# Experts chosen in the router's own step, and GpSimd's additions and scatters taken in turn, in a fused cross-attention and mixture-of-experts kernel

### Which function is being tuned?

```
x = x + tanh(g_xattn) * attention(context, layernorm(x))
x = x + tanh(g_ffn)   * experts(layernorm(x))
attention(c, q): Q = c wq^T, K = q wk^T, V = q wv^T; softmax(Q K^T) V       (one head, 256 wide)
experts(x):  scores = x Wg^T over 8 experts; each token keeps its two best experts
             y_e = W3_e (silu(W1_e x) * (W2_e x)),  hidden width 704
             out = sum over the two chosen experts of score_e * y_e
```

### Which lines change?

Six edits, in DVE's and POOL's lists alone. PE and ACT have the same instructions in the same order as before.

- `choose(m)` stands in the router's own step, behind `maxima` and ahead of `residual`; before it opened the next step.
- `second_moments` of the sequence routed in step `n+1` stands near the beginning of step `n` (for sequences 0 and 1 still at its end), and `deviations(n)` makes its rstd with the one of the first moments, so one step earlier. In the pairs both are moved ahead likewise.
- `full_pairs` stands at the end of step 13.
- POOL scatters a sequence one step earlier, and in the pairs its additions and scatters stand in turn: one addition, four scatters, one addition. The wait for the stores of x (`s_x2st`) stands behind the scatter of sequence 9 and the next two powers.
- In pair 6 `slots(15)` stands ahead of `pads`, and `other_slots` follows at once, ahead of `combined(6)`; before it stood behind `low(6)`.
- The plan of the later slots has one column for each slot (31) and not for each tile (55); the second tile's row is found by an addition.

```diff
-    LATE = 2 * LATE_PAIRS + SINGLES
+    LATE = LATE_PAIRS + SINGLES
...
             for n in range(-1, B):
-                deviations(n)
-                if n - 2 in AT_STEP:
-                    scatter(AT_STEP[n - 2])
+                if live(n + 1):
+                    deviations(n)
                 if n in AT_STEP:
                     low_rows(AT_STEP[n])
-            scatter(IN_STEPS - 2)
+                if n - 1 in AT_STEP:
+                    scatter(AT_STEP[n - 1])
             second_deviations(IN_STEPS)
-            for k in range(2):
-                pool.wait_ge(s_x2st[k], 16 * (B // 2))
...
             for i in range(SLOTS + 1):
+                if i == 0:
+                    scatter(IN_STEPS - 1)
+                if i + 1 in AT_PAIR:
+                    second_deviations(AT_PAIR[i + 1])
+                if i == len(AT_PAIR):
+                    scatter(B - 1)
+                if i == 1:
+                    for k in range(2):
+                        pool.wait_ge(s_x2st[k], 16 * (B // 2))
                 if i >= 2 and pair(i - 2):
                     add_rows(i - 2, 1)
-                if i == 0:
-                    scatter(IN_STEPS - 1)
-                if i - 1 in AT_PAIR:
+                if i in range(1, len(AT_PAIR)):
                     scatter(AT_PAIR[i - 1])
+                if i >= 1:
+                    add_rows(i - 1, 0)
                 if i in AT_PAIR:
                     low_rows(AT_PAIR[i])
-                if i + 1 in AT_PAIR and i >= 0:
-                    second_deviations(AT_PAIR[i + 1])
-                if i >= 1:
-                    add_rows(i - 1, 0)
...
-                if n - 1 in AT_STEP:
-                    choose(AT_STEP[n - 1])
                 if live(n + 2):
                     first_moments(n + 2)
+                if n + 1 in AT_STEP and AT_STEP[n + 1] < n - 1:
+                    second_moments(AT_STEP[n + 1])
...
-                if n == COUNT_STEP:
-                    full_pairs()
+                if n in AT_STEP:
+                    choose(AT_STEP[n])
...
                 if live(n - 1):
                     residual(n - 1)
-                if n + 1 in AT_STEP:
+                if n + 1 in AT_STEP and AT_STEP[n + 1] == n - 1:
                     second_moments(AT_STEP[n + 1])
...
+                if n == COUNT_STEP:
+                    full_pairs()
...
                 if chosen:
                     choose(AT_PAIR[at - 1])
+                if at + 1 in AT_PAIR and at >= 0:
+                    second_moments(AT_PAIR[at + 1])
                 if at in AT_PAIR:
                     high_rows(AT_PAIR[at])
...
                             dve.wait_ge(s_cnt, 2)
+                        slots(AT_PAIR[at - 1])
+                        if AT_PAIR[at - 1] == B - 1:
                             pads()
-                        slots(AT_PAIR[at - 1])
-                    if at + 1 in AT_PAIR:
-                        second_moments(AT_PAIR[at + 1])
+                            other_slots()
                     combined(i, expert[u])
                     low(i, k)
-                    if chosen and AT_PAIR[at - 1] == B - 1:
-                        other_slots()
```

85 lines of the change are left out of this document (41 added, 44 removed).

### Where does the old version spend its time?

One profiled execution on the slowest core, in us unless ns is written; L12 is line 12 of the kernel. 1 busy time (PEld: TensorE's weight loads), 2 busy tenths in 40 slices (PEclk: granted clock), 3 DMA queues, 4 the chain that ended last, 5 costly groups with the idle time before them and its releaser, 6 DMA issues.

```text
span 625.0 us, 14783 instructions
## 1 busy us (share of the span) xinstructions
PE 581.5 (93%) x4765; PEld 510.1 (82%) x4765; DVE 315.8 (51%) x859; ACT 329.6 (53%) x473; POOL 271.7 (43%) x245
## 2 busy tenths in 40 slices
PE   5998899889799799995999999999999999999995
PEld 4787787778687699984898998988989989888783
DVE  2688776787674675575333343343333433433331
ACT  3887887688583445441444454344444543444441
POOL 3155756474743676764223323333233233333322
PEclk9999998899799799997999999999999999999998
DMA  7576768665422233353232232322322323222312
GB/s 251 166 233 195 216 198 266 199 190 189 149 89 89 64 90 74 78 145 70 45 62 38 46 61 45 58 41 45 62 38 52 56 44 59 40 36 44 61 28 25
DMA packets 52371, 61.50 MB, mean 98 GB/s; under 512 B 7632, under 2 KB 46160, under 8 KB 52304
## 3 DMA queue, kind: packets, MB, share of 16 engines
q1 hardware_dynamic: 34656, 38.15, 20.3%
q0 software_dynamic: 13296, 18.23, 16.7%
q10 hardware_dynamic: 4352, 4.20, 2.0%
HBM read 36.90 MB, written 23.66 MB: 97 GB/s over the span
## 4 chain that ended last, share of the span: by engine, by line
PE 78%; DVE 10%; ACT 4%; issue 3%; POOL 2%; DMA 1%; POOLq 0%; SPq 0%; DVEq 0%; ACTq 0%
PE psum L928 34%; PE psum L957 20%; PE psum L803 12%; PE psum L937 4%; PE psum L857 2%; PE psum L841 2%; PE psum L796 2%; DVE w_lo L1068 1%; DVE w_lo L1061 1%; PE psum L946 1%; ACT w_hi L664 1%; DVE xa L1139 1%; DMA out<-xa 1%; DVE stats L1147 1%; ACT arena L659 1%
## 5 line engine op out<-in xcount | busy, mean ns | idle before, releaser
L603 POOL DMA_INDIRECT out<-w_in,id_s x71 | 127.0, 1789 | 243.3 <-ACT w_in L751 133.7
L928 PE MATMUL psum<-arena,w_hi 128*128 128x256 f16 x1408 | 213.4, 275 | 0.5 <-DVE xa L1139 0.4
L928 PEld LDWEIGHTS psum<-arena,w_hi 128*128 x1408 | 138.0, 99 | 17.8 <-issue 1.0
L928 PE MATMUL psum<-arena,w_lo 128*128 128x256 f16 x704 | 135.4, 274 | 0.0
L683 ACT ACTIVATE arena<-psum 128x1024 f16<-128x1024 f16 (+1 forms) x39 | 36.9, 946 | 99.5 <-PE psum L857 99.5
L569 POOL DMA_INDIRECT rows_by_expert<-xn2r,slot_i x64 | 68.4, 1069 | 34.0 <-issue 17.7
L1350 DVE SCALAR_TENSOR_TENSOR arena<-psum,h_unit,arena 128x1280 f32<-128x1280 f32 x32 | 49.5, 1548 | 57.4 <-PE psum L928 57.4
L928 PEld LDWEIGHTS psum<-arena,w_lo 128*128 x704 | 69.3, 98 | 8.5
L803 PE MATMUL psum<-arena 128*128 128x256 f32 x256 | 67.4, 412 | 1.1 <-ACT arena L633 0.9
L727 ACT ACTIVATE arena<-psum,w_unscale 64x256 f32<-64x256 f32 x32 | 15.0, 468 | 94.5 <-PE psum L928 88.5
L957 PE MATMUL psum<-w_hi,arena 128*128 x396 | 56.5, 277 | 2.2 <-DVE arena L1367 2.2
(11 more groups left out here) (180 smaller groups left out, 898.4 us busy)
## 6 DMA issues: line engine op xcount, KB each, us to landing
xa<-rows_by_expert SPq DMA_DIRECT2D x71, 136.0 KB
w_in<-in_W1T SPq DMA_DIRECT2D x8, 704.0 KB
w_in<-in_W3T SPq DMA_DIRECT2D x8, 640.0 KB
w_in<-in_W2T SPq DMA_DIRECT2D x8, 640.0 KB
arena<-in_ctxT SPq DMA_DIRECT2D x16, 256.0 KB, 6.3
xa<-in_x SPq DMA_DIRECT2D x16, 256.0 KB, 6.5
out<-xa ACTq DMA_DIRECT2D x16, 256.0 KB
out<-w_in,id_s POOLq DMA_INDIRECT x71, 4.4
```

What stands on the lines that cost most here:

```text
L603: pool.indirect_dma_start(out=out[:, :], out_offset=bass.IndirectOffsetOnAxis(ap=id_s[:, t8:t8 + 1], axis=0), in_=y_s[:, t8 % 4, :], in_of ...
L928: ins = pe.matmul(flat_ps[:, j * N2:(j + 1) * N2], w12[w_part][:, c, bass.ds(e * (2 * H) + j * P, P)], xg_t[:, k, x_part, c, :], start=(q ...
```

### How fast was the old version?

| what | us |
|---|---|
| time, median of 3 runs | 623.44 (622.62 to 624.33) |
| the profiled execution, its own time | 626.7 |
| its span in the profile | 625.0 |
| PE busy in the span | 581.5 (93%) |
| DVE, ACT, POOL busy | 315.8, 329.6, 271.7 |
| mean granted clock of PE | 0.974 of full speed |

### What did the forecast say?

PE was taken to bound the kernel, so only its waits and low-clock stretches before about 293 us could be won. 7.9 + 6.6 + 2.2 = 16.7 off 626.7, less 3.3, gave 606.7 us; range 600.5 to 613.

### Did it help?

Faster: a run takes 2.6% less time than it did.

| | before | changed |
|---|---|---|
| median | 623.58 (622.62 to 624.33, 4 runs) | 607.37 (605.06 to 610.01, 4 runs) |
| ratio to before, 95% interval | | 0.9742 (0.970 to 0.9785) |
| profiled execution; its span | 626.7; 625.0 | 606.95; 605.1 |
| PE idle in the span (span less PE busy) | 43.5 | 31.8 |
| mean granted clock; span times what it lacks | 0.974; 16.3 us | 0.993; 4.2 us |

A forecast was written before the change was run, and what follows sets the result against it.

The forecast's parts named there:

- The steps, 7.9: Router steps: `weight_sum` no longer waits for a `choose` that opens the step; 4.52 + 1.8 + 0.85 + 0.75 = 7.9 us gained.
- Steps 4 and 10: In these steps the `choose` gap is traded for a smaller wait for halves at `rank`: 0.85 and 1.8 us gained.
- Steps 6 and 12: `weight_sum` waits of 2.30 and 2.22 us for `choose` in these steps go whole: 4.52 gained.
- Step 3: A small wait of `weight_sum` for `choose` here goes whole: 0.60 us gained.
- steps 8 and 14: Routers here wait for halves, not `choose`; both waits (1.34 and 3.03 us) were let stand, within 0.3.
- From the profile to the median: Whole kernel: profiled 626.7 less 16.7 is 610.0, less its 3.3 us above the median gives 606.7.
- Pair 1, 6.6: At `router(11)`: the 3.58 us gap and 3.4 of low clock behind it go, less 0.4 for moved second moments.
- Pairs 6 to 8, 2.2: Earlier plan removes pair 8's 7.28 us wait for rows; a new 3.3 wait plus 3.3 low clock comes in pair 7.
- Rival 1: Moved `choose` stretches beside GpSimd's work: up to 8.4 us lost in the steps, 614.6, or 610.7 if half do; 17%.
- Rival 2: No low clock behind pair 7's wait (3.3 us), and waits of steps 8 and 14 shrink or cost less: 601.8; 18%.
- Rival 3: Sequence 15's scatter or the plan's new place holds pair 8's rows: 2 to 7 us more, 609 to 614; 5%.
- Rival 4: Low parts end later, so weight loads come late: up to 2.8 us waited in each of ten steps, 634.7; 3%.

The follow-up runs named there:

- e5: The changed kernel itself run again, unaltered, as a control: 608.00 us (604.04 to 613.99).
- e4: The changed kernel with `choose` back at the start of the next step: 611.73 us, ratio 0.9796 to the kernel before.
- e1: The changed kernel with GpSimd's wait for the stores of x back ahead of the scatter of sequence 9: 610.83 us, ratio 0.9768 to the kernel before.
- e9: The changed kernel with x-store wait ahead of sequence 9's scatter, `choose` in the next step and the plan behind pair 6's low part: 617.87 us, ratio 0.9921.
- e12: The changed kernel with GpSimd subtracting one more half of the rows into a spare tile ahead of each `low_rows` of the pairs: 615.74 us, one run.
- e11: The changed kernel with `combined(6)` ahead of the plan, `full_pairs` behind step 14's `choose`, and context loads issued ahead of the weights' loads: 609.38 us, ratio 0.9791.

### Why was the prediction right, point by point?

- **The bound.** Right: 275 us from pair 9 on are PE alone as before, and all of the gain lies ahead of 283 us but for 1 us of clock at the very end.
- **The steps, 7.9.** 9.1 by step 15 and 8.3 at pair 0, so the sum is right, but it is a sum of errors in both directions. Steps 4 and 10 went as worked out: halves late by 0.6 (forecast 0.4), `rank` waits 0.9 (1.2). Steps 6 and 12 gave 1.2 and 1.0 in place of 2.3 and 2.2. The sentence that failed is "PE's later instructions waited for nothing, so both gaps go whole": once PE came earlier, the routers of 6 and 12 waited 0.43 and 0.46 for halves and the weight sums behind them 0.57 and 0.31 for the squares. Step 3 gave nothing either (0.48 for halves): DVE's `shift`, ahead of these halves, was held by GpSimd's low rows, 1.02 us for 0.13, and without that the halves would have been there before the router asked (an estimate from these rows: 44.94 less 0.89 is 44.05, and the router asked at 44.86). What made good for it are steps 8 and 14, "I let both waits stand": the waits did shrink by 0.5 and 0.4 only, but the low clock behind them did not come (step 8) or was shorter (step 14), 2.5 and 2.3 in all. The two are not alike. Behind step 8's wait of 1.34 the clock was 0.76 for 7 us in the kernel before, which I had not looked at; behind the 0.82 to 0.84 that are left it is 1.00 in all ten traces that have this wait. Step 14's part is chance: with the same wait the clock fell in six traces of eight (e5).
- **From the profile to the median.** Here luck helped. I took the 3.3 us by which the profiled execution lay above its median off the forecast as well, as if the change left them alone. The profiled executions differ by 19.75 where I had 16.7, so that step was 3 us short; but the excess of the one of before was in part low clock that the change removes, and the medians differ by 16.2. The two errors cancel.
- **What the choose is worth.** By e4, 4 us of it, not the 7.9 of which I made it the cause.
- **Pair 1, 6.6.** 7.2 in the profile: the gap of 3.58 gone and full clock behind it. e1 gives 3.20 of wait back, e9 1.25, and e1's ratio moves by 1.6 to 3.2 us: the 3.58 and the clock's 3.4 are what they cost in the profiled execution of before, not what they cost always.
- **Pairs 6 to 8, 2.2.** 3.3. The wait of 3.3 in pair 7 is 3.81, and the plan ended at 261.8, 8.8 after `slots(15)` began (8.3 forecast: 268.5 to 276.8). The clock fell behind it as assumed, but I had priced that at 3.3 us, and it is 1.7 (0.76 over the 7 us behind the wait): 1.6 less, with 0.5 more of wait, makes the 2.2 a 3.3. The rows were released by the zero rows, 1.35 us after the plan; I had not named these as late.
- **Rival 1** (a stretched `choose`): in the ten of the steps two rows are held a little, `hot` in steps 8 and 14, 0.44 and 0.27 us for 0.19. One stretches in pair 6 (`hot`, 2.23), where DVE has the slack. Its mechanism is real (e12), and it did cost in the steps, but at `shift` in step 3 and not at `choose`; `nbias` is held for 1.06 and 1.10 us in two more steps.
- **Rival 2** (the clock holds): in part. It held in step 8; in pair 7 it fell, for half the price.
- **Rival 3** (the end of the plan costs more): no, PE waits for no rows at pair 8.
- **Rival 4** (the weights late): the loads land 4.8 to 5.4 us after their issue (median; the earlier trace rows bounded it by 6.5 and 10.4, and so the lower bound was no bound), and no step waits 2.8 us for them (2.62 at most, in e12; e11's order of loads apart, 2.69). But PE's wait for the squares is the one that grew as others went: 1.2 us before, 1.2 and 1.4 in e9 and e4, which have `choose` back, and 2.3 to 7.2 in the others, e11 apart.

### What carries over to other kernels?

When a wait is removed, follow the engine to its next two waits: here half of what two steps gave was waited for again within a step. Price the wait from the trace and the slow clock behind it apart: PE's waits of 0.8 us and more for DVE repeat here to 0.1 us, those that hang on the landing of a DMA differ by 2 us between executions, and the slow clock may or may not come. When the profiled run is above its median, ask whether the change removes just that excess before taking it off a second time. Before a load is issued earlier, look up what frees its buffer, not only how busy the DMA engines are.

### What did the runs show of the hardware?

- The clock behind a gap differs from execution to execution: behind the same wait of 2.58 to 2.64 us it fell in six traces of eight, among them one of the two of the same kernel. Behind the waits of 3.6 to 3.8 in pair 7 it fell in all seven that had it (0.76 to 0.79 over 7 us), behind those of 0.82 to 0.84 in step 8 in none of ten. What decides between the two no run here shows. The Trainium skill, "TensorE: Matmul & The Clock Gate", section "Part 1: The HAM clock gate", says of the start of a kernel that the number of matmuls at the low clock varies between runs of the same kernel; here the like is seen in the middle of one, behind its gaps.
- A DVE instruction with two tiles in SBUF that starts while GpSimd subtracts two tiles ends when GpSimd does: 0.13 us became 1.02 and 1.69, and 2.30 with 0.6 us more of GpSimd's work; one that reads PSUM in place of the second tile took its usual 0.17. The Trainium skill, "GPSIMD Engine Reference", section "Key points", names two SBUF inputs or a 2-port mode as the condition, and these traces agree with the first half. `id_s` in the earlier trace rows is a copy with one input, and it was held too, to 0.04 us behind the end of the subtraction (270.16), though it had started 0.63 ahead of it; no row shows in which mode it ran, so it speaks neither for nor against the page.
- GpSimd's subtraction has a record of 1.77 us in place of 1.15 where an indirect DMA was issued just before it (198.38 for 1.61, still running at 199.53). Its records overlap there, so how much of the 1.77 is work and how much is waiting for the one before it is not shown.
